# Four graph layers with layer norms: epsilon carried in the row statistics, layer 3 output rows by broadcast, and a new order

## The edit

1. The statistics buffer has room for a third triple. GpSimd writes it once at the start: count 0, mean 0, squared deviations 128 * epsilon. `bn_aggr` over three triples then gives the variance with epsilon in it, and the instruction that added epsilon is gone. GpSimd's power reads `mv` directly. Behind the last aggregate VectorE now waits for it.
2. The output rows of layer 3 were four instructions of 32 columns (multiply by the reciprocal row sum, add the residual). They are now one multiplication over 128 columns, with the reciprocals broadcast, and one addition.
3. `COSTS`, `URGENCY`, `HASTE` and `SLACK` have new values, and the urgencies of score, mask, prelu, exp, turn and evac are separate for each layer, so every engine's order is another.

```diff
-    "center": {VECTOR: 0.53}, "stats": {VECTOR: 0.8}, "norm": {VECTOR: 0.53},
+    "center": {VECTOR: 0.62}, "stats": {VECTOR: 0.76}, "norm": {VECTOR: 0.55},
-    "exp": {SCALAR: 0.67}, "evac": {SCALAR: 0.52, VECTOR: 0.62}, "turn": {TENSOR: 0.46}, "prep": {TENSOR: 1.7},
+    "exp": {SCALAR: 0.66}, "evac": {SCALAR: 0.5, VECTOR: 0.61}, "turn": {TENSOR: 0.48}, "prep": {TENSOR: 0.8},
-    "pv2": {VECTOR: 1.2}, "pv3_out": {VECTOR: 1.6}, "rstd": {GPSIMD: 0.85}, "block_rstd": {GPSIMD: 0.5},
+    "pv2": {VECTOR: 1.1}, "pv3_out": {VECTOR: 1.25}, "rstd": {GPSIMD: 0.75}, "block_rstd": {GPSIMD: 0.6},
...
+def name_of(stage, n):
+    return f"{stage} of layer {n[0]}" if isinstance(n, tuple) and len(n) == 4 else stage
...
-                urgency = way_from(step) + URGENCY.get(step[0], 0.0) + URGENCY.get(f"{step[0]} {step[1]}", 0.0)
+                name = name_of(stage, n)
+                urgency = way_from(step) + URGENCY.get(name, 0.0) + URGENCY.get(f"{name} {b}", 0.0)
...
-HASTE = 9
-SLACK = 0.114
+HASTE = -30
+SLACK = 0.04
...
-        stats, mv = each("stats", [P, C, 6]), each("mv", [P, C, 2])
-        vare, rstd = each("vare", [P, C]), each("rstd", [P, C])
+        stats, mv = each("stats", [P, C, 9]), each("mv", [P, C, 2])
+        rstd = each("rstd", [P, C])
...
+            for b in range(BATCH):
+                nc.gpsimd.memset(stats[b][:, :, 6:8], 0.0).then_inc(pool_const, 1)
+                nc.gpsimd.memset(stats[b][:, :, 8:9], P * EPS).then_inc(pool_const, 1)
...
-                nc.gpsimd.tensor_tensor(rstd[b][:, rows], vare[b][:, rows], half_neg[:, rows], ALU.pow).then_inc(ln_rstd[b], 1)
+                nc.gpsimd.tensor_tensor(rstd[b][:, rows], mv[b][:, rows, 1], half_neg[:, rows], ALU.pow).then_inc(ln_rstd[b], 1)
...
             def stats_step(b, part):
                 n, half = part
                 rows = chunks_of(half)
+                dve.wait_ge(pool_const, 3 + 2 * BATCH)
                 for c in range(C)[rows]:
-                    link(nc.vector.bn_stats(stats[b][:, c, :], u_s[b][:, c, :]))
+                    link(nc.vector.bn_stats(stats[b][:, c, 0:6], u_s[b][:, c, :]))
                 linked()
                 for c in range(C)[rows]:
-                    link(nc.vector.bn_aggr(mv[b][:, c, :], stats[b][:, c, :]))
+                    ins = nc.vector.bn_aggr(mv[b][:, c, :], stats[b][:, c, :])
+                ins.then_inc(ln_var[b], 1)
+                dve.wait_ge(ln_var[b], half_count(n, half))
+
+            def block_stats(b, n, c):
+
+                link(nc.vector.bn_stats(stats[b][:, c, 0:6], t_s[b][:, c, :]))
                 linked()
-                nc.vector.tensor_scalar(vare[b][:, rows], mv[b][:, rows, 1], EPS, None, ALU.add).then_inc(ln_var[b], 1)
...
-                nc.vector.tensor_scalar(vare[b][:, c:c + 1], mv[b][:, c, 1:2], EPS, None, ALU.add).then_inc(ln_var[b], 1)
+                nc.vector.bn_aggr(mv[b][:, c, :], stats[b][:, c, :]).then_inc(ln_var[b], 1)
+                dve.wait_ge(ln_var[b], ln_count(n, c))
...
             def pv3_out_step(b, c):
...
-                for h in range(H3):
-                    head = slice(h * DC, (h + 1) * DC)
-                    ins = nc.vector.scalar_tensor_tensor(t_s[b][:, c, head], target_banks[b][:, head],
-                                                         rden[b][:, columns][:, h:h + 1], y2[b][:, c, head],
-                                                         ALU.mult, ALU.add)
-                ins.then_inc(rows_out[b], 1)
+                nc.vector.tensor_tensor(t_s[b][:, c].rearrange("p (h d) -> p h d", h=H3),
+                                        target_banks[b][:, 0:P].rearrange("p (h d) -> p h d", h=H3),
+                                        rden[b][:, columns].unsqueeze(2).broadcast_to([P, H3, DC]), ALU.mult)\
+                    .then_inc(rows_out[b], 1)
                 dve.wait_ge(rows_out[b], c + 1)
-                block_stats(b, c)
+                link(nc.vector.tensor_tensor(t_s[b][:, c], t_s[b][:, c], y2[b][:, c, :], ALU.add))
+                linked()
+                block_stats(b, 5, c)
```

More of the change, by code:

```diff
@@ L61 @@
 COSTS = {
[L62 to L65, removed]
+    "score": {TENSOR: 0.22}, "turn": {TENSOR: 0.48}, "sum": {TENSOR: 1.02}, "ctx": {TENSOR: 0.62}, "ctxT": {TENSOR: 0.58},
+    "wo": {TENSOR: 1.05}, "x1T": {TENSOR: 0.27}, "up": {TENSOR: 0.87}, "down": {TENSOR: 0.88}, "rel": {TENSOR: 0.86},
+    "relout": {TENSOR: 0.88}, "y1T": {TENSOR: 0.26}, "s2": {TENSOR: 0.88}, "targets": {TENSOR: 0.95}, "targets3": {TENSOR: 0.47}, "wh": {TENSOR: 0.93},
+    "sum2": {TENSOR: 1.0}, "y2T": {TENSOR: 0.25}, "s3": {TENSOR: 0.82}, "h3": {TENSOR: 0.9}, "sum3": {TENSOR: 1.02},
     "pv3T": {TENSOR: 0.12},
-    "exp": {SCALAR: 0.67}, "evac": {SCALAR: 0.52, VECTOR: 0.62}, "sums_out": {SCALAR: 0.52}, "ctxT_out": {SCALAR: 0.52},
+    "exp": {SCALAR: 0.66}, "evac": {SCALAR: 0.5, VECTOR: 0.61}, "sums_out": {SCALAR: 0.52}, "ctxT_out": {SCALAR: 0.52},
     "x1T_out": {SCALAR: 0.52}, "up_out": {SCALAR: 0.58, VECTOR: 0.66}, "split_hi": {SCALAR: 0.52},
@@ L70 @@
     "rel_out": {SCALAR: 0.52, VECTOR: 0.62}, "y1T_out": {SCALAR: 0.52}, "wh_out": {SCALAR: 0.52}, "y2T_out": {SCALAR: 0.52},
-    "targets_out": {SCALAR: 0.52}, "prelu": {SCALAR: 0.65}, "pv3": {SCALAR: 0.17},
-    "qk_hi": {SCALAR: 0.65}, "qk_mid": {SCALAR: 0.6}, "qk_rest": {VECTOR: 0.7}, "qk_lo": {VECTOR: 0.63},
-    "b3w": {VECTOR: 0.2}, "prep": {TENSOR: 1.7}, "prep_out": {VECTOR: 1.0}, "qk": {TENSOR: 0.95}, "select": {TENSOR: 0.66}, "sym": {TENSOR: 0.52}, "load_adjT": {GPSIMD: 0.9},
+    "targets_out": {SCALAR: 0.52}, "prelu": {SCALAR: 0.62}, "pv3": {SCALAR: 0.17},
+    "qk_hi": {SCALAR: 0.65}, "qk_mid": {SCALAR: 0.55}, "qk_rest": {VECTOR: 0.7}, "qk_lo": {VECTOR: 0.63},
+    "b3w": {VECTOR: 0.2}, "prep": {TENSOR: 0.8}, "prep_out": {VECTOR: 1.0}, "qk": {TENSOR: 0.95}, "select": {TENSOR: 0.66}, "sym": {TENSOR: 0.52}, "load_adjT": {GPSIMD: 0.9},
     "select_out": {SCALAR: 0.52, VECTOR: 0.62}, "v": {TENSOR: 1.0},
@@ L76 @@
     "mask": {VECTOR: 0.62}, "bias0": {VECTOR: 0.62}, "ctx_out": {VECTOR: 0.6},
-    "wo_out": {VECTOR: 0.72}, "stats": {VECTOR: 0.8}, "center": {VECTOR: 0.53}, "norm": {VECTOR: 0.53},
+    "wo_out": {VECTOR: 0.72}, "stats": {VECTOR: 0.76}, "center": {VECTOR: 0.62}, "norm": {VECTOR: 0.55},
     "down_out": {VECTOR: 0.75},
     "split_rest": {VECTOR: 0.6}, "split_lo": {VECTOR: 0.6}, "rel_masks": {VECTOR: 0.6}, "relout_out": {VECTOR: 0.75},
-    "masks": {VECTOR: 1.4}, "s2_out": {VECTOR: 0.2}, "s3_out": {VECTOR: 0.37}, "h3_out": {VECTOR: 0.62},
-    "pv2": {VECTOR: 1.2}, "pv3_out": {VECTOR: 1.6}, "block_norm": {VECTOR: 0.27},
-    "rstd": {GPSIMD: 0.85}, "block_rstd": {GPSIMD: 0.5}, "residual0": {GPSIMD: 2.5},
+    "masks": {VECTOR: 1.4}, "s2_out": {VECTOR: 0.2}, "s3_out": {VECTOR: 0.3}, "h3_out": {VECTOR: 0.62},
+    "pv2": {VECTOR: 1.1}, "pv3_out": {VECTOR: 1.25}, "block_norm": {VECTOR: 0.27},
+    "rstd": {GPSIMD: 0.75}, "block_rstd": {GPSIMD: 0.6}, "residual0": {GPSIMD: 2.5},
     "residual1": {GPSIMD: 1.25}, "residual2": {GPSIMD: 1.25}}
@@ L329, in plan @@
         for step in ready:
+            stage, b, n = step
             more = limits(step)
@@ L377 @@
 URGENCY = {
[L378 to L387, removed]
[3 rows of a table removed]
@@ L391 @@
[L391 to L394, removed]
[5 rows of a table removed]
-    "select 0": 163, "select 1": -134.5, "select_out": -108.5, "select_out 0": 187.5, "select_out 1": 177.5,
@@ L401 @@
-    "split_hi": -181, "split_hi 0": -0.5, "split_hi 1": 104.5, "split_lo": 77, "split_lo 0": -36.5,
-    "split_lo 1": -123, "split_mid": 10, "split_mid 0": -100.5, "split_mid 1": 25, "split_rest": -14.5,
-    "split_rest 0": -19, "split_rest 1": 60.5, "stats": 57, "stats 0": 156, "stats 1": -5, "sum": -91.5,
[11 rows of a table removed]
+    "b3w": 198.5, "b3w 0": -101.5, "b3w 1": 40, "bias0": 213.5, "bias0 0": 12, "bias0 1": 90, "block_norm": -64,
+    "block_norm 0": 31.5, "block_norm 1": 26.5, "block_rstd": -22.5, "block_rstd 0": -35, "block_rstd 1": 110.5,
@@ new lines @@
+    "center": 166, "center 0": 10.5, "center 1": -76, "ctx": -137.5, "ctx 0": -97, "ctx 1": -149.5, "ctxT": 17,
+    "ctxT 0": 64.5, "ctxT 1": -31.5, "ctxT_out": 109, "ctxT_out 0": 18, "ctxT_out 1": -19.5, "ctx_out": 108.5,
+    "ctx_out 0": -120, "ctx_out 1": 32.5, "down": -112, "down 0": -76, "down 1": -2.5, "down_out": 48.5,
[9 rows of a table added]
+    "masks 1": 23.5, "norm": -10.5, "norm 0": 57.5, "norm 1": -31.5, "prelu of layer 2": -11,
[5 rows of a table added]
+    "qk_hi 1": -130, "qk_lo": -53.5, "qk_lo 0": 97, "qk_lo 1": 2, "qk_mid": -246, "qk_mid 0": 11.5,
@@ new lines @@
+    "qk_mid 1": -49.5, "qk_rest": -24, "qk_rest 0": 233, "qk_rest 1": 3, "rel": 4, "rel 0": -50.5, "rel 1": -2,
+    "rel_masks": -153, "rel_masks 0": 140, "rel_masks 1": 44.5, "rel_out": -16.5, "rel_out 0": -69.5,
+    "rel_out 1": 138, "relout": -3.5, "relout 0": -112, "relout 1": 28.5, "relout_out": 70.5,
[5 rows of a table added]
```

(30 more changed lines are left out.)

## The program it belongs to

```python
x = _layernorm(x + _L0_gnn_ref(x, adj, ...), axis=-1)   # 8 heads of masked attention, layer norm, feed-forward, layer norm
x = _layernorm(x + _L1_gnn_ref(x, ...), axis=-1)        # four relation sums: masks_r @ x, then @ weight_r
x = _layernorm(x + _L2_gnn_ref(x, adj, W, a), axis=-1)  # graph attention, one head
x = _layernorm(x + _L3_gnn_ref(x, adj, W, b, a), axis=-1)  # graph attention, 4 heads of 32 columns
```

```python
def _layernorm(x, axis=-1, eps=1e-05):
    m = jnp.mean(x, axis=axis, keepdims=True)
    v = jnp.var(x, axis=axis, keepdims=True)
    return (x - m) / jnp.sqrt(v + eps)
```

## Baseline

| | before |
|---|---|
| median of 3 runs | 226.6 us (226.58 to 226.88) |
| the profiled execution's own time | 225.99 us |
| its span, slowest core | 223.8 us (cores 222.0 to 223.8) |
| TensorE matmul busy | 194.3 us, 87% |
| VectorE busy | 178.4 us, 80%, 568 instructions |
| ScalarE busy | 162.2 us, 72% |
| GpSimd busy | 45.4 us, 20% |
| chain that ended last, by engine | PE 41%, DVE 19%, ACT 18%, issue 14%, DMA 4%, POOL 1% |

### Profiler output for the unedited kernel

One profiled execution on the slowest core, in us unless ns is written; L12 is line 12 of the kernel. 1 busy time (PEld: TensorE's weight loads), 2 busy tenths in 40 slices (PEclk: granted clock), 3 DMA queues, 4 the chain that ended last, 5 costly groups with the idle time before them and its releaser, 6 DMA issues.

```text
span 223.8 us, 5314 instructions; the slowest of 8 cores (222.0 to 223.8 us)
## 1 busy us (share of the span) xinstructions
PE 194.3 (87%) x1842; PEld 137.7 (62%) x1866; DVE 178.4 (80%) x568; ACT 162.2 (72%) x314; POOL 45.4 (20%) x61
## 2 busy tenths in 40 slices
PE   7799798999899999989999975999988879767781
PEld 2346556777686688765776762667857658535460
DVE  7649899998999987993356699623799999899963
ACT  2556799788898994894225682038999999999970
POOL 8033020000056302220042037310120231010301
PEclk9999999999999999999999999799999999999997
DMA  3959963598649300000000000000000000000000
GB/s 94 174 150 122 181 151 97 61 131 146 119 153 126 61 3 3 1 4 0 0 3 1 3 0 1 0 3 0 0 3 13 13 3 0 15 12 0 15 15 23
DMA packets 8458, 10.64 MB, mean 48 GB/s; under 512 B 1296, under 2 KB 7184, under 8 KB 8432
## 3 DMA queue, kind: packets, MB, share of 16 engines
q1 hardware_dynamic: 5712, 7.02, 15.4%
q0 software_dynamic: 2432, 2.89, 9.1%
q10 hardware_dynamic: 288, 0.39, 0.5%
HBM read 10.30 MB, written 2.10 MB: 55 GB/s over the span
## 4 chain that ended last, share of the span: by engine, by line
PE 41%; DVE 19%; ACT 18%; issue 14%; DMA 4%; POOL 1%; DVEq 0%; POOLq 0%; ACTq 0%
PE work_ps L914 9%; PE tr_ps L805 8%; ACT probs L1064 7%; DVE masked L1233 6%; DMA adj_s<-adj_in 4%; ACT masked L1100 4%; PE acc_ps L818 3%; PE work_ps L885 3%; ACT probs L1059 3%; ACT probsT L1069 3%; DVE probsT L1239 3%; PE scores_ps L849 2%; PE work_ps L779 2%; PE work_ps L892 2%; PE scores_ps L892 2%
## 5 line engine op out<-in xcount | busy, mean ns | idle before, releaser
L805 PE MATMUL tr_ps<-ident,probs 128*128 128x128 f32 x416 | 63.6, 279 | 13.6 <-ACT probs L1064 7.2
L805 PEld LDWEIGHTS tr_ps<-ident,probs 128*128 128x128 f32 x416 | 46.0, 141 | 30.2 <-ACT probs L1064 17.1
L1069 ACT ACTIVATE probsT<-tr_ps 128x512 f32<-128x512 f32 x68 | 39.0, 593 | 10.5 <-PE tr_ps L805 10.2
L1059 ACT ACTIVATE probs<-masked,negmax 128x512 f32<-128x512 f32 x64 | 43.3, 716 | 2.6 <-DVE negmax L1233 2.6
L1233 DVE CUSTOM_DVE_ANT_0 masked<-scores_ps,bias 128x512 f32<-128x512 f32 x51 | 34.1, 685 | 7.3 <-PE scores_ps L849 3.3
L1100 ACT ACTIVATE masked<-masked,s_c 128x513 f32<-128x513 f32 x40 | 27.7, 720 | 2.4 <-DVE s_c L1355 2.2
L1064 ACT ACTIVATE probs<-masked 128x512 f32<-128x512 f32 x40 | 28.5, 717 | 0.2
L914 PE MATMUL work_ps<-stack,y_parts 128*128 128x512 bf16 x91 | 24.1, 395 | 2.8 <-ACT y_parts L1085 2.4
L1239 DVE COPY probsT<-tr_ps 128x512 f32<-128x512 f32 x36 | 24.3, 686 | 2.4 <-PE tr_ps L805 2.2
L1233 DVE CUSTOM_DVE_ANT_0 masked<-stack,adj_s 128x512 f32<-128x512 f32 x32 | 21.4, 687 | 6.0 <-issue 4.0
L698 POOL TENSOR_TENSOR rstd<-vare,half_neg 128x2 f32<-128x2 f32 x16 | 12.6, 785 | 62.1 <-DVE vare L1268 61.9
(11 more groups left out here) (173 smaller groups left out, 322.1 us busy)
## 6 DMA issues: line engine op xcount, KB each, us to landing
stack<-parts_d SPq DMA_DIRECT2D x42, 64.0 KB, 3.9
parts_d<-scratch SPq DMA_DIRECT2D x12, 128.0 KB, 3.6
adj_s<-adj_in POOLq DMA_DIRECT2D x2, 512.0 KB, 11.5
adjT_s<-adjT_in POOLq DMA_DIRECT2D x2, 512.0 KB, 8.1
rest_s<-rest_w_in SPq DMA_DIRECT2D x1, 960.0 KB, 7.8
more_s<-more_w_in SPq DMA_DIRECT2D x1, 514.0 KB, 11.9
x_s<-x_in SPq DMA_DIRECT2D x2, 256.0 KB, 9.7
out<-y SPq DMA_DIRECT2D x8, 64.0 KB, 1.5
```

The lines of the kernel that those rows point to most:

```text
L805: ins = nc.tensor.transpose(tr[t % 2][:, c * P:(c + 1) * P], probs[:, t % DEEP, c * P:(c + 1) * P], ident[:])
L1059: nc.scalar.activation(probs[:, t % DEEP, :], masked[:, t % DEEP, 0:N], ACT.Exp, bias=negmax[:, t:t + 1], scale=-1.0).then_inc(exp_done, 1)
L1069: nc.scalar.activation(probsT[:, t % TURNED_DEEP], chunks(tr[t % 2]), ACT.Copy).then_inc(evac_act, 1)
```

## Expected

No single engine was taken to bound the kernel; TensorE, ScalarE and VectorE fill different stretches. From 226.6 us it took 1.3 for hand-overs and 1.0 for the new order: 224.3 us, range 221.3 to 227.2.

## On the chip

New time over old: 1.0069, so slower.

| | before | after |
|---|---|---|
| median of 13 runs | 226.35 us (225.71 to 227.21) | 228.34 us (226.10 to 230.76) |
| ratio | | 1.0069, 95% interval 1.0048 to 1.0090: slower |
| profiled execution's own time, span | 225.99, 223.8 us | 229.33, 227.3 us |
| spans of the eight cores | 222.0 to 223.8 us | 222.0 to 227.3 us |
| VectorE instructions | 568 | 530 |

The change made the kernel slower by 0.7%, and its runs are spread wider. The cores' view of after shows where to look: the fastest core takes as long as before, the slowest 3.5 us more, and the span follows the granted clock of TensorE.

The account below looks back on a forecast made before the run.

Parts of the forecast that it names:

- the new order brings 1 us: Between 160 and 212 us, copies of turned tiles move from ScalarE to relieved VectorE: 1 us gained, uncertain in sign.
- Epsilon and the hand-overs, 1.3 us: On VectorE, dropping the instruction that adds epsilon saves about 0.22 us per hand-over; those on the path give 1.3 us.
- six hand-overs: Of 32 VectorE hand-overs saved, six were counted on the path that sets the end, 1.3 us.
- The aggregate over nine elements: VectorE's aggregate reads nine elements in place of six, put at a few ns more.
- Output rows of layer 3, almost nothing: Layer 3's four small instructions take 0.73 us together; two 128x128 ones with a wait make 0.72 to 0.80 us.
- The other side: New order makes TensorE wait longer between graphs or in the last 12 us: costs 3 us, 228.3 us; slower 0.23.

## Looking back

### Why the prediction was wrong

The forecast was 224.3 us, in a range of 221.3 to 227.2, and faster with a chance of 0.67. The kernel took 228.34 us, slower than before by 0.69% (0.48 to 0.90).

**Main cause.** In the new order TensorE's granted clock falls from 2.4 to 1.2 GHz more often, each time for 3 to 7 us, mostly behind a gap in which TensorE idles. Each fall costs its core 1.0 to 2.7 us, mostly 1.6, and the time is that of the worst of eight cores. The profile of the changed kernel has nine falls in six cores and three in the slowest one (227.3 us, clock 0.977, against 222.0 us at 0.993); that of the kernel before has four, at most one in a core. Six of the nine follow a gap of 2.46 to 2.69 us near 130 us, where filler (matmuls that nobody needs, put there to keep TensorE active) waits for its PSUM bank. The kernel before has a gap of 2.35 us of its own near 136 us, behind which four cores fell; the other three falls, near 12, 75 and 190 us, have no match in its profile. Moving a single copy on ScalarE, so that the waiting filler starts 2.2 us earlier, took the changed kernel from a ratio of 1.0069 to one of 0.9939, or 2.9 us less (median 224.46 us), although the move changes that stretch by only 0.07 us in a core whose clock stays up.

**The step that failed: the new order brings 1 us.** The prediction expected copies of turned tiles to move from ScalarE to the relieved VectorE between 160 and 212 us. They did move: in core 0 ScalarE makes 7 of them there in place of 13, and VectorE 25 in place of 16. But ScalarE stayed as busy in that stretch (51.7 us of 52, before 51.3), and no gain shows. With the edited instructions in both kernels, the new order has a ratio of 1.0069 and the old one 0.9948, so the term of -1.0 us measured +2.7 us; with the old instructions in both it measured +1.9 us (1.0082). Of the 2.7 us, 0.5 to 1.4 us are there at full clock (210.2 to 211.1 us between the first adjacency matmul and the end, against 209.7 in the old order with the same instructions), and the rest, 1.3 to 2.2 us, is put down to falls. The sum had no term for the clock.

**Epsilon and the hand-overs, 1.3 us.** The size came out right. The edited instructions in the old order took 224.86 us, a ratio of 0.9948 (0.9908 to 0.9987) to before or 1.2 us; at full clock they save 1.4 us in a core. This is both instruction edits together, and that six hand-overs lie on the path was not checked one by one. The aggregate over nine elements costs 8 to 14 ns more, as the prediction put it.

**Output rows of layer 3, almost nothing.** It priced two 128x128 instructions at 0.72 to 0.80 us, by one with three operands that took 352 ns. They took 292 ns each and 0.62 us together, against 0.73 for the four of before: a gain of 0.1 us a block.

**The other side.** The prediction named the right place, an order in which TensorE waits longer for its tiles between graphs, and even the time, 228.3 us, but that number is luck, as it priced 3 us of waiting against the gain. A 2.5 us wait that nobody else feels costs nothing by itself: in the changed kernel a core with that gap and no fall was the fastest, 222.0 us. What costs is the clock behind it. The profile of before had this in sight: a clock of 0.94 between 140 and 160 us in core 0, and spans of 223.8 and 223.3 us at 0.986 beside 222.3 and 222.0 at 0.992. The prediction used that window only for the busy times.

That TensorE's clock has just these two levels is also what the Trainium skill says ("TensorE: Matmul & The Clock Gate", Part 1: The HAM clock gate); by that section, the activity is judged in windows that run freely and don't start with the kernel. The traces agree with both as far as they go: the clock in fine windows is 1.00 or 0.50, and cores with the same gap of 2.35 us in the kernel before fell in four cases of eight.

**What stays open.** How much of the 2.9 us that moving the copy gained belongs to the falls near 12 and 75 us, which lie ahead of it and weren't in its one profile. What sets the clock falling near 187 us: with the new order and the old instructions six of eight cores fell there, behind two waits of only 0.97 and 0.92 us that all eight have. And whether a fill of every gap in the new order would bring it below the best kernel run here, the edited instructions in the old order with sixteen filler matmuls (223.91 us, ratio 0.9910, 0.9876 to 0.9945); this wasn't tried.

### What to carry to other kernels

Read the granted clock of every core and the gaps of TensorE before pricing a new order: a gap like those here (2.2 to 3.7 us) can cost nothing inside it and 1 to 3 us behind it, on whichever cores it hits, and the slowest core is the time. Short waits don't rule a fall out. Filler work helped here only where its bank was free when the gap began, so look at what the filler itself waits for. A planner that knows only durations can't see either; judge its order on the chip apart from the instruction edits that come with it, as the two may have opposite signs.

### What the runs showed of the hardware

I had not expected the share of cores that fell to follow the length of a single gap so evenly. In each of these places all eight cores have much the same gap; each row is one profiled execution:

| kernel, near | gap, us | cores that fell |
|---|---|---|
| edited instructions, old order, no filler, 135 us | 3.7 | 8 of 8 |
| after, 130 us | 2.5 to 2.7 | 6 of 8 |
| new order, old instructions, 130 us | 2.5 to 2.7 | 5 of 8 |
| before, 136 us | 2.35 | 4 of 8 |
| edited instructions, old order, 135 us | 2.2 | 2 of 8 |
| after with the copy moved, 129 us | 0.4 | 0 of 8 |
| edited instructions, old order, sixteen fillers, 137 us | 0.2 | 0 of 8 |
| new order, old instructions, 99 us | 1.3 | 0 of 8 |
| new order, old instructions, 187 us | two of 0.9 to 1.0, 5 us apart | 6 of 8 |
| after, 190 us | 0.75 | 1 of 8 |
| after with the copy moved, 186 us | 0.75 | 1 of 8 |

The last three rows don't fit: the length of the longest gap isn't all that counts, and the runs don't show what else does.

Nor had I expected that a fall often begins only behind its gap, after the first matmuls there have run at full speed, as in core 0 of before, whose gap ended at 137.8 us and whose clock was still 1.00 from 134 to 138 us and 0.62 on average in the four after:

```profile
137.84 2.08 PE L914 MATMUL work_ps<-stack,y_parts 128*128 128x512 bf16 x7 [2.35 <-ACT y_parts L1085]
```
```profile
134.00:138.00 4.00, 1.65 (x8) 0.62 (x7) 3.79 (x12) 0.63 (x1) 2.56 (x2) 1.00 0.00 0
138.00:142.00 4.00, 3.78 (x12) 1.73 (x12) 3.72 (x15) 0.63 (x1) 3.00 (x3) 0.62 0.00 2
```

A reader who looks only for slow matmuls will thus blame the stretch behind, and miss the gap that caused it. The filler itself cost nothing: with none, seven or sixteen of these matmuls ahead of it, the first relation sum of graph 1 started 11.9 us behind the projection of graph 0 in every core.
